# Six and seven picked slots in turn in layer four, and two scans moved into the next chunk

## What was changed

Layer four picks six slots in chunks with b = 0 and seven in chunks with b = 1 (the seventh alone, as a fourth group), so a chunk with b = 1 has 16 rows to gather in place of 17. In layers three and four scan lanes 2 and 3 of a chunk are no longer done at its end, but in the next chunk, behind the side and the one-hots of that chunk's first pair; lane 1 follows the third group. ScalarE's copy of the sums and the next spread of the flags move with them, ahead of the placing of the last picked slots. The output banks of the products now alternate from each chunk's first slot, so that its product waits for all placings of the chunk before. The core of the diff (the counting of semaphores for unequal chunks is left out):

```diff
-    ALL_PICKS = [8, 8, 5, 6]
+    ALL_PICKS = [[8, 8], [8, 8], [5, 5], [6, 7]]
...
-        def rel_out(layer, b, i):
-            odd = (b * ALL_PICKS[layer] + i) % 2
+        def rel_out(layer, i):
+            odd = i % 2
...
+                def copy_run(trip, b):
+                    act.wait_ge(s_scan[b], trip + (layer * PAIRS + 1))
+                    act.wait_ge(s_wr[b], 16 * (trip + layer * PAIRS))
+                    nc.scalar.copy(slots_of(run[b][:, :]), by_slot(msgT[b][:, :, :, :])).then_inc(s_run[b], 1)
+
                 def rel_chunk(trip, b):
                     nxt = following(trip, b)
-                    for q in range(PLACES[layer]):
+                    for q in range(PLACES[layer][nxt[1] if nxt else b]):
                         if nxt:
                             copy_turned(*nxt, q)
+                        if q == 0 and not whole(trip, b):
+                            copy_run(*((trip, 0) if b else (trip - 1, 1)))
+                            spread(layer, trip, b)
                         if q:
                             if nxt:
                                 place_rel(*nxt, q - 1)
                         elif not whole(trip, b):
-                            place_rel(trip, b, PLACES[layer] - 1)
+                            place_rel(trip, b, PLACES[layer][b] - 1)
                             rel_message(trip, b)
...
+                        if layer > 1:
+                            if not next_chunk:
+                                copy_run(trip, b)
+                            continue
...
                     slot = rel_slots(layer, trip, b) + 2 * q + s
-                    if some(slot - 1):
-                        pe.wait_ge(s_put, slot - 1)
+                    free = slot if 2 * q + s == 0 else slot - 1
+                    if some(free):
+                        pe.wait_ge(s_put, free)
...
+                groups = PLACES[layer][nxt[1] if nxt else b]
 
                 def ahead(q):
                     if after:
-                        select_rel(layer, *after, q)
-
-                for q in range(PLACES[layer]):
+                        wanted = PLACES[layer][after[1]]
+                        for n in range(q, wanted if q + 1 == groups else min(q + 1, wanted)):
+                            select_rel(layer, *after, n)
+
+                def finish_earlier():
+                    if not whole(trip, b):
+                        scan_lane(1 - b, 2)
+                        scan_lane(1 - b, 3)
+
+                for q in range(groups):
                     if nxt:
                         side_rel(layer, *nxt, q)
                         ahead(q)
+                    if q == 0:
+                        finish_earlier()
                     if q == 1 and not whole(trip, b):
                         carry_in(layer, trip, b)
                         scan_lane(b, 0)
@@ -1393,16 +1416,20 @@
                         if nxt:
                             choose_rel(layer, *nxt, q - 1)
                     elif not whole(trip, b):
-                        choose_rel(layer, trip, b, PLACES[layer] - 1)
+                        choose_rel(layer, trip, b, PLACES[layer][b] - 1)
                         if layer == 3:
                             rel_message(layer, trip, b)
+                    if q == 2 and not whole(trip, b):
+                        scan_lane(b, 1)
                 if whole(trip, b):
                     if layer == 3:
                         rel_message(layer, trip, b)
                     carry_in(layer, trip, b)
                     scan_lane(b, 0)
-                for lane in range(1, Q):
-                    scan_lane(b, lane)
+                    scan_lane(b, 1)
+                if not nxt:
+                    scan_lane(b, 2)
+                    scan_lane(b, 3)
```

More of the change, by code:

```diff
@@ L60, in gnn_stack @@
     HOT_PAIRS = 4
-    PLACES = [-(-k // 2) for k in ALL_PICKS]
+    PLACES = [[-(-k // 2) for k in both] for both in ALL_PICKS]
     PICKED_CHUNKS = 2 * PAIRS - 1
@@ L76, in rows_in @@
     def rows_in(layer, trip, b):
-        before = sum((C - k) * PAIRS + (0 if b else k) for k in ALL_PICKS[:layer])
-        some, extra = C - ALL_PICKS[layer], (0 if b else ALL_PICKS[layer])
+        before = sum((C - k[b]) * PAIRS + (0 if b else k[0]) for k in ALL_PICKS[:layer])
+        some, extra = C - ALL_PICKS[layer][b], (0 if b else ALL_PICKS[layer][0])
         return 16 * (some * trip + (some + extra + before))
-    assert NG * G == COLS and COLS == 25 and PLACES[:2] == [4, 4] and FOLD == 4 and max(ALL_PICKS) <= 8 and ROWS_OF_COLS * P <= 2048
+    assert NG * G == COLS and COLS == 25 and PLACES[:2] == [[4, 4], [4, 4]] and FOLD == 4 and max(map(max, ALL_PICKS)) <= 8 and ROWS_OF_COLS * P <= 2048
     def dram(name, shape):
@@ L151, in gnn_stack @@
         bit_values = {n: sb(f"bit_values{n}", [P, len(rel_bits_of[n])], i32) for n in (2, 3)}
-        rel_bits = [sb(f"rel_bits{b}", [P, 6, 7], i32) for b in range(2)]
-        rel_side = [sb(f"rel_side{b}", [P, 6, 2]) for b in range(2)]
+        rel_bits = [sb(f"rel_bits{b}", [P, 7, 7], i32) for b in range(2)]
+        rel_side = [sb(f"rel_side{b}", [P, 7, 2]) for b in range(2)]
         picked_T = sb("picked_T", [P, 2, P])
@@ L243, in rel_out, with together @@
             return psB[:, (2 + odd) * BANK:(3 + odd) * BANK]
-        def together(layer, q):
-            return min(2, ALL_PICKS[layer] - 2 * q)
+        def together(layer, b, q):
+            return min(2, ALL_PICKS[layer][b] - 2 * q)
         hist = psA[:, 3 * BANK:3 * BANK + 2 * HC]
@@ L386, in pick_number, with counted @@
             return 2 * trip + (layer * PICKED_CHUNKS + b - 1)
-        def picks_before(layer, trip, b):
-            k = ALL_PICKS[layer]
-            return 2 * k * trip + (k * (b - 1) + (ALL_PICKS[0] * PICKED_CHUNKS if layer else 0))
         def places_before(layer, trip, b):
-            k = PLACES[layer]
-            return 2 * k * trip + (k * (b - 1) + (PLACES[0] * PICKED_CHUNKS if layer else 0))
+            return 2 * 4 * trip + (4 * (b - 1) + (4 * PICKED_CHUNKS if layer else 0))
+        def counted(counts, first, layer, trip, b):
+            both = sum(counts[layer])
+            earlier = sum(sum(counts[l]) * PAIRS - counts[l][0] for l in range(first, layer))
+            return both * trip + (earlier - (0 if b else counts[layer][0]))
         def rel_slots(layer, trip, b):
-            k = ALL_PICKS[layer]
-            return 2 * k * trip + (k * (b - 1) + (layer - 2) * ALL_PICKS[2] * PICKED_CHUNKS)
+            return counted(ALL_PICKS, 2, layer, trip, b)
         def rel_pairs(layer, trip, b):
-            k = PLACES[layer]
-            return 2 * k * trip + (k * (b - 1) + (layer - 2) * PLACES[2] * PICKED_CHUNKS)
+            return counted(PLACES, 2, layer, trip, b)
         LEVELS = {2: 4, 3: 3}
         def levels_before(layer, trip, b):
-            k = LEVELS[layer] * ALL_PICKS[layer]
-            return 2 * k * trip + (k * (b - 1) + (layer - 2) * LEVELS[2] * ALL_PICKS[2] * PICKED_CHUNKS)
+            return counted([[LEVELS.get(l, 0) * k for k in both] for l, both in enumerate(ALL_PICKS)], 2, layer, trip, b)
         def some(count):
@@ L558, in body @@
                         pool.sem_inc(s_go, 1)
-                        for s in range(C if whole(trip, b) else C - ALL_PICKS[layer]):
+                        for s in range(C if whole(trip, b) else C - ALL_PICKS[layer][b]):
                             nc.gpsimd.indirect_dma_start(
@@ L640, in copy_turned @@
                 def copy_turned(trip, b, q):
-                    n = together(layer, q)
+                    n = together(layer, b, q)
                     act.wait_ge(s_rturn, rel_pairs(layer, trip, b) + q + 1)
@@ L645, in place_rel @@
                 def place_rel(trip, b, q):
-                    for i in range(2 * q, 2 * q + together(layer, q)):
+                    for i in range(2 * q, 2 * q + together(layer, b, q)):
                         act.wait_ge(s_level, levels_before(layer, trip, b) + LEVELS[layer] * (i + 1))
-                        at = (C - ALL_PICKS[layer] + i) * D
-                        nc.scalar.copy(got[b][:, at:at + D], rel_out(layer, b, i)[:, 0:D]).then_inc(s_put, 1)
+                        at = (C - ALL_PICKS[layer][b] + i) * D
+                        nc.scalar.copy(got[b][:, at:at + D], rel_out(layer, i)[:, 0:D]).then_inc(s_put, 1)
                 def stage_attr(trip, b):
@@ L657, in place @@
                 def place(trip, b, j):
-                    at = (C - ALL_PICKS[layer] + 2 * j) * D
+                    at = (C - ALL_PICKS[layer][b] + 2 * j) * D
                     act.wait_ge(s_fold, places_before(layer, trip, b) + j + 1)
@@ L666, in rel_message @@
                         if not whole(trip, b):
-                            act.wait_ge(s_put, rel_slots(layer, trip, b) + ALL_PICKS[layer])
+                            act.wait_ge(s_put, rel_slots(layer, trip, b) + ALL_PICKS[layer][b])
```

(51 more changed lines are left out.)

## What the kernel has to compute

```python
# layer three (32 relations)              # layer four (16 relations)
msg = src_feats @ rw * mask[:, None]      transformed = einsum('nd,rdo->nro', h, weight)
out = out.at[target_idx].add(msg)         msg = transformed[src, rel_type] * norm
out = out / in_degree + x @ self_w + b    agg = segment_sum(msg, dst)
x = _layernorm(x + out)                   x = _layernorm(x + relu(agg))
```

## The kernel as it stood

| what | before |
|---|---|
| device time, median of three | 3277.0 us |
| device time of the profiled execution | 3277.7 us |
| its span | 3275.9 us |
| 2500 to 3200 us (layer four): PE / DVE / ACT / POOL busy | 615.64 / 555.88 / 140.75 / 529.21 us of 700 |
| 1580 to 2300 us (mostly layer three): PE / DVE / ACT / POOL busy | 642.52 / 523.73 / 191.25 / 508.37 us of 720 |
| granted TensorE clock in these two stretches | 0.99 / 0.98 of full speed |

### One profiled run, no edit

One profiled execution on the slowest core, in us unless ns is written; L12 is line 12 of the kernel. 1 busy time (PEld: TensorE's weight loads), 2 busy tenths in 40 slices (PEclk: granted clock), 3 DMA queues, 4 the chain that ended last, 5 costly groups with the idle time before them and its releaser, 6 DMA issues. The chain is left out here.

```text
span 3275.9 us, 64767 instructions
## 1 busy us (share of the span) xinstructions
PE 2741.7 (84%) x22967; PEld 2139.4 (65%) x22967; DVE 2291.8 (70%) x4339; ACT 735.8 (22%) x1474; POOL 2283.3 (70%) x2368
## 2 busy tenths in 40 slices
PE   5489999997599998996879999999956989888982
PEld 4378888886478887885456666666634666666662
DVE  8777677765556666664367777777754888888884
ACT  0011111111123323232612222222232221222220
POOL 4577777776677777775077777777754777777774
PEclk9999999998699999997989999999978999999996
DMA  3122222222243443433712222222223222222221
GB/s 62 26 64 72 62 62 64 71 62 58 58 110 100 114 104 100 117 101 88 303 46 64 63 54 63 63 54 63 63 98 125 63 55 63 63 63 63 63 63 46
DMA packets 127390, 253.63 MB, mean 77 GB/s; under 512 B 60853, under 2 KB 60853, under 8 KB 123973
## 3 DMA queue, kind: packets, MB, share of 16 engines
q1 hardware_dynamic: 49318, 173.89, 15.2%
q0 software_dynamic: 74784, 76.73, 12.2%
q10 hardware_dynamic: 3229, 2.23, 0.4%
HBM read 107.38 MB, written 144.78 MB: 77 GB/s over the span
## 5 line engine op out<-in xcount | busy, mean ns | idle before, releaser
L560 POOL DMA_INDIRECT got<-table,idx x2237 | 2134.5, 954 | 841.5 <-issue 676.9
L931 PE MATMUL psA<-hist_mem,ytiles 128*128 128x256 bf16 (+1 forms) x7623 | 788.7, 263 | 13.0 <-DVE ytiles L1321 13.0
L931 PEld LDWEIGHTS psA<-hist_mem,ytiles 128*128 128x128 bf16 x7623 | 676.3, 99 | 99.9 <-DVE ytiles L1321 13.3
L838 PE MATMUL psB<-hist_mem,ytiles 128*128 128x256 bf16 (+1 forms) x5544 | 559.7, 263 | 69.6 <-ACT got L660 69.0
L838 PE MATMUL psB<-parts,ytiles 128*128 128x256 bf16 (+1 forms) x5544 | 558.5, 263 | 48.8 <-ACT got L660 37.6
L838 PEld LDWEIGHTS psB<-hist_mem,ytiles 128*128 128x128 bf16 x5544 | 487.6, 99 | 134.8 <-issue 55.3
L838 PEld LDWEIGHTS psB<-parts,ytiles 128*128 128x128 bf16 x5544 | 487.1, 98 | 113.1 <-issue 39.4
L1264 DVE TENSOR_TENSOR_SCAN msgT<-psB,msgT 128x368 f32<-128x368 f32 x544 | 471.4, 910 | 4.9 <-DVE msgT L1255 0.2
L1328 DVE COPY_PREDICATED psB<-rel_bits,psB 128x64 f32<-128x64 int32 (+3 forms) x922 | 320.4, 350 | 95.2 <-DVE psB L1328 16.8
L951 PE MATMUL psB<-attr_mem,picked_T 128*128 128x512 f32 x724 | 345.9, 600 | 16.2 <-ACT got L649 14.9
L721 ACT COPY run<-msgT 128x1472 f32<-128x1472 f32 x136 | 193.0, 1419 | 211.4 <-DVE msgT L1264 211.4
(11 more groups left out here) (201 smaller groups left out, 2374.7 us busy)
## 6 DMA issues: line engine op xcount, KB each, us to landing
running_sums<-run SPq DMA_DIRECT2D x136, 736.0 KB
got<-table,idx POOLq DMA_INDIRECT x2237
table<-ytiles SPq DMA_DIRECT2D x25, 1024.0 KB, 4.1
attr_mem<-in_edge_attr_dram SPq DMA_DIRECT2D x68, 368.0 KB
table<-ytiles SPq DMA_DIRECT2D x25, 512.0 KB, 2.6
ends_sum<-running_sums,end_i POOLq DMA_INDIRECT x100, 2.5
table<-side SPq DMA_DIRECT2D x5, 160.0 KB, 2.7
table<-feats SPq DMA_DIRECT2D x5, 160.0 KB, 2.2
```

Of the source, the lines that this page charges most:

```text
L560: nc.gpsimd.indirect_dma_start(out=got[b][:, s * D:(s + 1) * D], out_offset=None, in_=tables[layer], in_offset=bass.IndirectOffsetOnAxis(a ...
L838: last = nc.tensor.matmul(folded(j)[:, i, 0:w, :], hot_pair(j)[:, i, c, :], table_parts[layer][:, FOLD * c:FOLD * c + w, k * D:(k + 1) * D ...
L931: last = nc.tensor.matmul(rel_fold[:, s, 0:w, :], hot_pair(q)[:, s, c, :], table_parts[layer][:, FOLD * c:FOLD * c + w, k * D:(k + 1) * D] ...
```

## Measured

New time over old: 1.0183, so slower.

The changed kernel takes 3336.75 us (median of four runs, 3336.47 to 3337.81) against 3278.3 us for the kernel before (a fourth run counted): a ratio of 1.0183, 95% interval 1.0166 to 1.0201, so 58 us slower. All of it lies in layer four. The first gather of layer four starts at 2485.70 us, before at 2486.02. From the first to the last of the 34 messages it takes 2515.6 to 3275.9 us, that is 760.3 us or 46.08 us for a pair of chunks; before it was 2516.0 to 3216.4, that is 700.4 us or 42.45 us for a pair.

What follows compares the result with a forecast made beforehand. GpSimd set layer four's pace; VectorE would take over: 41.4 to 41.9 us of work plus new waits, about 44.4 us a pair, 2.2 more, about 35 us over 16.5 pairs. Forecast 3311 us, 8 in 10 between 3278 and 3329.

Steps and rivals of the forecast that it cites:

- the two new waits: Layer four, VectorE: about 1.7 us idle a pair for TensorE; message waits for placing, about 1 us or 0.3.
- the room that VectorE was given: Layer four: VectorE waits only about 3.1 us in a 42.2 us pair, so it needs 39.1 us itself.
- GpSimd sets the pace before, and 21 us could be gained: Layer four: gathers run back to back; 17 fewer at 1.24 us would save 21 us if the others kept up.
- VectorE needs 39.1 us in a pair and the seventh pick 2.3 to 2.8 more: Layer four: VectorE's work becomes 41.4 to 41.9 us a pair of chunks, against GpSimd's 40.9.
- VectorE's waits of 3.1 us in a pair are slack: Layer four: waits of 1.32 us for rows and 0.24 for TensorE per chunk are subtracted whole from 42.2 us.
- Behind the single pick VectorE waits about 1.7 us for TensorE: After the fourth group's side TensorE needs 4.1 us; VectorE has only a 2.47 us choosing and the bits.
- The placing behind ScalarE's copy costs about 1 us after a single pick and 0.3 after a pair: Last pick's placing stands behind ScalarE's 1.42 us copy and the spread, so layer four's message waits that long.
- Layer three is untouched: GpSimd keeps the pace there: the message's 2.63 us wait for rows covers the later placing and shared bank.

## Afterwards

### Why the prediction was wrong

Forecast were 3311 us (3278 to 3329), slower by about 1%. Measured were 3336.75, slower by 1.83%: the direction and the two new waits held; the room that VectorE was given did not, and every term was too small.

The main cause of the outcome: the change trades 1.2 us of GpSimd in a pair of chunks of layer four for 2.7 us of VectorE, which had only 1.4 us to give, and the moved scans uncover waits for TensorE on top. The parts were timed one by one. Taking the gather away brought 20 us (3253.07 against 3273.32); the seventh pick with the scans where they were made the kernel 29 us slower (3304.07 against 3275.07), so its computing costs some 50. The new order with six picks left the time as it was (3275.74 against 3275.07), but only because GpSimd, at 42.45 us a pair, hides it: VectorE's own pair is 42.77 us there, and 41.1 in the old order with one gather less, where it does not wait for rows either. With the seventh pick nothing hides it any more, the pair goes from 44.44 to 46.57 us, and the new order costs another 30 to 33 us of time.

Point by point:

- GpSimd sets the pace before, and 21 us could be gained: right; with one gather less in every second chunk and nothing in its place the kernel took 20 us less.
- VectorE needs 39.1 us in a pair and the seventh pick 2.3 to 2.8 more: the addition measured 2.68 us, in the range. The base was 39.58, since the pair of 42.2 us was taken from rounded durations; the one read lasted 42.51 (42.45 on average).
- VectorE's waits of 3.1 us in a pair are slack, so that it needs only 39.1 us: this step failed. They were taken off whole, and about half of them cannot go. A wait shows only the last releaser. Beneath the 1.32 us for the rows lay one of 0.45 to 0.54 us for the placed picks, and the waits of 0.24 us for TensorE came back in every run. The kernel with one gather less shows the floor: from the fourth message to the 33rd VectorE did not wait for rows, and a pair took 41.1 us, 39.65 of work and 1.47 of such waits, 2 us above the 39.1 of the sum.
- Behind the single pick VectorE waits about 1.7 us for TensorE: right, and mis-sized; the terms that it names, 4.1 us less 2.47 and some 0.4 for the bits, make 1.2 and not 1.7. It measured 2.03 us, since TensorE's first pick starts 0.25 us behind the end of the single side and 0.24 us pass from its last matmul to VectorE, which the estimate had left out in part. That the scans cause it was shown by moving one of them back into the gap: the wait fell to 1.35 us and the time by 10 to 12. It is not peculiar to the single pick: with six picks in the new order VectorE waited 0.33 and 0.53 us for TensorE in each chunk, which the prediction has at nothing.
- The placing behind ScalarE's copy costs about 1 us after a single pick and 0.3 after a pair: it measured 1.08 and 0.54, but only 0.63 of these 1.62 us belong to the new order. With the placing put first again the waits were 0.45 and 0.54, and the time fell by 10 to 11 us.
- Layer three is untouched: right. From its first gather to the first of layer four it took 859.3 us, before 858.4.

For one pair the sum was 41.65 + 1.7 + 1.3 = 44.65 us by the middle of its terms (44.4, which was used, is its lower end); the measured pair has 42.26 + 2.03 + 1.62 and 0.66 of further TensorE waits, 0.48 of them taken for slack and 0.18 new, 46.57. Each term was too small by 0.3 to 0.7 us, all on the same side, and 16.5 pairs multiply that.

The seventh pick costs more than half of a pair of picks (2.68 us against half of 4.6), as an instruction on half the elements takes more than half the time. In the list by shapes of the changed kernel, 2515 to 3215 us (busy us, mean ns), the first step of the side takes 274 ns for one slot of 128 elements and 427 for two:

```profile
L1349 DVE COPY_PREDICATED psA<-rel_bits,psA 128x256 f32<-128x256 int32 x89 | 38.0, 427 | 40.3 <-PE psA L940 38.0
L1349 DVE COPY_PREDICATED psA<-rel_bits,psA 128x128 f32<-128x128 int32 x14 | 3.8, 274 | 0.0
```

The Trainium skill, page "VectorE: DVE Perf Modes", section "The TRN2 errata", gives a VectorE instruction that reads PSUM and writes SBUF as 120 cycles plus one per element at 0.96 GHz, which would be an estimated 258 and 392 ns for these two lengths. This instruction reads and writes PSUM, and the trace lies 6 and 9% above the estimates.

What sets the pace before could not be read from busy shares. In layer four TensorE was busy for 615.64 us of 700, VectorE for 555.88, GpSimd for 529.21, and GpSimd it was: a gather counts 0.94 us as busy and then 0.30 of issue, so an engine that never waits shows 76%. The Trainium skill, page "Perfetto Trace Analysis", section "Identifying the Most-Contended Engine", names occupancy as the measure for Vector and GpSimd; here the measurement decides otherwise, as taking 17 gathers away brought 20 us. The list of waits, in which GpSimd waits for nothing but issue, gave the answer.

What stays open: with the seventh pick and the old order VectorE works about 42.5 us in a pair and waits about 2 for TensorE and the placing. No run took these waits away alone, so whether 42.5 can be reached is not shown; by that number the change would at best have equalled the kernel before (42.45). Nor were the two partial repairs of the new order, the placing put first and lane 1 scanned last, run together, and the new rule for the output banks was not timed alone.

### What to carry to other kernels

Before work is moved from the engine that sets the pace to another, count the other's own work in one period, and do not take all its waits as slack: under the wait that a row names lies the next-latest releaser, and one run with the first engine's work simply taken away shows that floor. Work that stands between a request to another engine and the use of its answer is doing something even where it looks misplaced; when it is moved, ask what the engine has left to do until the answer comes. A change that leaves the time as it was can still have cost the engine behind the pace: look at how long its own period is before more is put on it. Where a sum consists of terms that repeat sixteen times, an error of half a microsecond on one side in each of four is some 33 us.

### What the runs showed of the hardware

In the kernel with the new order and six picks no message from the third to the 33rd waited for rows, and VectorE's pair of 42.77 us was longer than GpSimd's 42.45, while the time was that of before (1.0003): with two buffers VectorE ran 0.3 us a pair behind the engine that sets the pace and caught up in the last two chunks, so an equal time does not show an equal load. Copying half the elements under a predicate took 64% of the time, 274 against 427 ns.
